# Attention and gated FFN on one core: a reordered head, and norms, turns and the last down product moved in the tail

## The diff under test

- The loads are put in another order. Three slices of 128 columns of the weights are loaded by themselves, and pair 0 is projected from them; the rest of the weights is split after that, its low halves by GpSimd. The slots and copies of x and w for later pairs are gone: PE reads the split tensors themselves.
- The first row maxima come ahead of pair 1's projections and of the FFN weights, which come between them. The x of batches 1 to 3 is turned and split in parts 1 to 3, and beta is added to it on VectorE in parts 2 to 4.
- In the last attention part two groups are turned instead of one, the first ahead of its steps. The sum inverse of the part before comes two additions sooner, its normalization after the additions.
- In the FFN groups, the last two groups' norms are taken one at a time, the second a group later. Some work is moved among the first groups. The last down product goes over four banks, hidden tile by hidden tile; its addition and statistics run in halves, and the output is written by ACT and DVE and stored in two pieces.

```diff
 (sync)
-            for b in range(B):
+            load_x(0)
+            for k, w in ((1, w_k), (0, w_q), (2, w_v)):
+                sp.dma_start(w_stage[k], w).then_inc(qkv_loaded[k], 16)
...
+            for b in range(1, B):
+                load_x(b)
...
 (gpsimd)
+            for at, k in enumerate((1, 0, 2)):
+                pool.wait_ge(w_high, at + 1)
+                pool.tensor_tensor(w_split[:, 1:, 2 * k + 1, :],
+                                   w_stage[k].rearrange("p (j n) -> p j n", n=128)[:, 1:, :],
+                                   w_split[:, 1:, 2 * k, :], ALU.subtract).then_inc(w_low, 1)
...
                 for g in range(GROUPS + 1):
+                    if g == 3:
+                        add_x(GROUPS - 2)
+                    if g in (4, 5):
+                        rstd_of(GROUPS - 6 + g, 1, 1)
+                    if g == 4:
+                        add_x(GROUPS - 1)
+                    if g >= 1:
+                        rstd_of(g - 1, 1, 2)
                     if g == 2:
                         rstd_of(GROUPS - 2, 2, 0)
-                    if g == 3:
-                        add_x(GROUPS - 2)
-                        add_x(GROUPS - 1)
-                    if g == 4:
-                        rstd_of(GROUPS - 2, 2, 1)
-                    if g >= 1:
-                        rstd_of(g - 1, 1, 2)
 (scalar)
+                if last:
+                    turn_kept(0)
                 for step in range(STEPS):
...
+                    if step == 7 and 1 <= p.number < B:
+                        split_x(p.number)
...
                 for g in range(GROUPS):
+                    if g >= 2:
+                        apply(g - 2, 2)
+                    if g in (3, 4):
+                        apply(GROUPS - 5 + g, 0)
                     silu(g, 0)
+                    if 1 <= g < GROUPS - 1:
+                        turn_kept(g + 1)
+                    if g in (4, 5):
+                        apply(GROUPS - 6 + g, 1)
+                    silu(g, 1)
                     if g == 0:
                         keep_sum(Pair(act, 0, LAST), last_spread, False)
...
 (tensor)
+            first_project(0, head_q, q_proj)
+            first_project(1, head_k, k_proj)
+            pe.wait_ge(q_high, 1)
+            pe.wait_ge(k_high, 1)
+            for m in range(6):
+                max_tiles(start, m, True)
...
+            project(w_split[:, 1, :, :], x0, 1, ring_of("K"), k_proj)
+            for m in range(6, HALF):
+                max_tiles(start, m, True)
+            turn_max(start, 0)
+            pe.wait_ge(row_max, HALF)
+            project_values(w0, x0, head_v)
+            pe.wait_ge(ffn_cast, 3)
+            turn_ffn(0)
...
+            project(w_split[:, 1, :, :], x0, 0, ring_of("Q"), q_proj)
+            pe.wait_ge(m_rows, 1)
+            turn_ffn(1)
+            pe.wait_ge(v_kept, 1)
+            turn_ffn(2)
...
+            project_values(w_split[:, 1, :, :], x0, ring_of("V"))
...
                 if m == 0 and not first:
...
+                    if 2 <= n.number <= B:
+                        pe.wait_ge(x_low, n.number)
                 if m == HALF:
...
+                    if n.number == LAST:
+                        pe.wait_ge(x1_low, 1)
...
+                if last:
+                    turn(0)
                 for step in range(STEPS):
...
                             turn_max((p, n)[old // KT], TURN_BEFORE[old])
+                            if old < KT and 1 <= p.number < B:
+                                turn_x(p.number)
...
                     if step == SPREAD_AT and last:
-                        turn(0)
+                        turn(1)
...
+            def last_down(g):
+                for j in range(HB):
+                    pe.wait_ge(h_ready, g * HB + max(j, 1) + 1)
+                    for t in range(GT):
+                        mm = pe.matmul(bank[t][:, 0:D], h_buf[g % 2][:, j * GROUP + t * 128:j * GROUP + (t + 1) * 128],
+                                       wd_t[:, j, :], start=j == 0, stop=j == HB - 1)
...
                 gate_up(0, 0)
+                gate_up(0, 1)
                 spread_sum(end, last_spread)
                 project_o(end.step(-1), beside)
-                gate_up(0, 1)
-                pe.wait_ge(y_added, LAST)
-                turn(1)
...
 (vector, last attention part)
+                turn_low(0)
...
                         if done == 8:
-                            turn_low(0)
-                        if done == 10:
                             invert(q)
-                        if done == 13:
-                            norm_o(q)
+                        if done == 9:
+                            turn_low(1)
+                norm_o(q)
                 split_sum(p, 0)
                 split_sum(p, 1)
 (vector, groups)
                 for g in range(GROUPS):
+                    if g == 2:
+                        norm_o(end)
                     hidden(g, 0)
-                    if g == 0:
-                        add_y(end.step(-1), beside)
-                        invert(end)
-                    if g + 1 < GROUPS:
+                    if 1 <= g < GROUPS - 1:
                         turn_low(g + 1)
-                    if g == 1:
-                        norm_o(end)
-                    if g == 4:
-                        stats_of(GROUPS - 1, 1)
...
-                    if g == 3:
-                        stats_of(GROUPS - 2, 1)
+                    if g in (3, 4):
+                        stats_of(GROUPS - 5 + g, 1)
                     hidden(g, 1)
+                    if g == 0:
+                        add_y(end.step(-1), beside)
                     hidden(g, 2)
-                add_x1(GROUPS - 1)
-                stats_of(GROUPS - 1, 2)
+                    if g == 0:
+                        invert(end)
+                last_out(GROUPS - 1)
```

More of the change, by code:

```diff
@@ L69, in attention_ffn_program @@
         w_split = sb("w_split", [128, PB, 6, 128], F16)
-        x_slot = sb("x_slot", [128, 2, S], F16)
-        w_slot = [sb(f"w_slot{s}", [128, 6, 128], F16) for s in range(2)]
+        sil_space = sb("sil_space", [128, GROUP], F32)
         wp_slot = [sb(f"wp_slot{s}", [128, D], F32) for s in range(2)]
@@ L135, in attention_ffn_program @@
         turned_ps = (bank[5], bank[7])
-        side = ps[:, 5 * 512:7 * 512]
-        x_ps = [ps[:, b % 2 * S:(b % 2 + 1) * S] for b in range(B)]
-        ffn_ps = [bank[k][:, 0:HIDDEN] for k in range(3)]
+        head_q, head_k, head_v = (ps[:, k * 512:(k + 2) * 512] for k in (2, 0, 6))
+        x_ps = [ps[:, (4 if b else 0) * 512:(6 if b else 2) * 512] for b in range(B)]
+        ffn_ps = [bank[k][:, 0:HIDDEN] for k in (4, 5, 6)]
         late = ps[:, 4 * 512:6 * 512]
@@ L164, in attention_ffn_program @@
         ffn_kept = sem("ffn_kept")
-        w_here = [sem(f"w_here{s}") for s in range(2)]
+        w0_loaded = sem("w0_loaded")
+        w0_high = sem("w0_high")
+        w0_low = sem("w0_low")
+        w_scaled = sem("w_scaled")
+        x_based = sem("x_based")
         wp_here = [sem(f"wp_here{s}") for s in range(2)]
-        x_here = sem("x_here")
         m_here = [sem(f"m_here{s}") for s in range(2)]
@@ L220, in attention_ffn_program @@
         out_ready = sem("out_ready")
+        last_ready = sem("last_ready")
         out_free = [sem(f"out_free{s}") for s in range(2)]
@@ L244, in attention_ffn_program @@
         SHARED = 3
+        BASE_FROM = B
         PREPARE_FROM = PB + 1
@@ L253, in prepare_step, with normed_once @@
             return None, None
+        def normed_once(g, k):
+            return GROUPS // 2 + g % 2 if k and g > GROUPS - 3 else g // 2 + 1
         def adds_to(step):
@@ L342, in _, with load_x @@
                 sp.sem_inc(out_free[s], 16)
-            for b in range(B):
+            def load_x(b):
                 sp.dma_start(x_tok[:, b * S:(b + 1) * S].rearrange("p (t d) -> p t d", d=D), x_t[b])\
                   .then_inc(x_loaded[b], 16)
[L347 to L355, removed]
+            load_x(0)
+            for k, w in ((1, w_k), (0, w_q), (2, w_v)):
+                sp.dma_start(w_stage[k], w).then_inc(qkv_loaded[k], 16)
+            for k, w in enumerate((w_gate, w_up)):
+                sp.dma_start(ffn_int[k].rearrange("p (j d) -> p j d", d=D), w.rearrange("(j p) d -> p j d", p=128))\
+                  .then_inc(ffn_loaded, 16)
+            sp.dma_start(ffn_int[2], w_down).then_inc(ffn_loaded, 16)
+            for vec, all_ in ((b_proj, b_all), (ln_gamma, gamma_all), (ln_beta, beta_all)):
+                sp.dma_start(all_[:, :], vec.rearrange("(a n) -> a n", a=1).to_broadcast([128, D]))\
+                  .then_inc(vec_loaded, 16)
+            for b in range(1, B):
+                load_x(b)
             def fetch_wp(m):
@@ L423, in _ @@
             spread_inverse(LAST)
[L425 to L431, removed]
+            for g in range(GROUPS - 1):
+                sp.wait_ge(out_ready, g + 1)
```

(164 more changed lines are left out.)

67 lines of the change are left out of this document (19 added, 48 removed).

## The computation

```python
q, k, v = (heads(x @ w) for w in (w_q, w_k, w_v))      # 16 heads of 64
p = softmax(q @ k.T * 64 ** -0.5)
y = (p @ v).reshape(4, 1024, 1024) @ w_proj + b_proj + x
y = layernorm(y, 1e-6) * ln_gamma + ln_beta
x = layernorm(x + y, 1e-5)
wg, wu, wd = w_gate / 127.0, w_up / 127.0, w_down / 127.0   # int32, hidden 384
h = silu(x @ wg.T) * (x @ wu.T)
out = layernorm(x + h @ wd.T, 1e-5)
```

## Baseline

| what | us |
|---|---|
| time, median of 3 (range) | 1343.98 (1342.69 to 1344.59) |
| the profiled execution: its own time | 1345.4 |
| the profiled execution: its span | 1343.6 |
| busy: PE, POOL, DVE, ACT | 1297.6, 1179.9, 1055.5, 822.2 |
| eight transposes of x in the head (L725), clock 1.00 | 1.94 |
| high half of x (L544), low half (L1002) | 1.02, 1.22 |
| one projection of 6 matmuls in the head (L739) | 2.72 |
| one row-max reduction (L1019), mean | 1.21 |
| four transposes of a turn in the tail (L932), on the chain | 0.44 |
| granted PE clock at 35 to 45 us, 55 to 65 us, 1290 to 1310 us | 0.50, 1.00, 0.83 |

### Profiler output for the unedited kernel

The page is one execution under the profiler, slowest core; times in us unless marked ns, Lnnn a source line. Parts: engine busy times, 40 slices in busy tenths (PEclk is TensorE's granted clock), DMA queues, the critical chain, the costliest instruction groups (busy, mean ns, idle before and its releaser), DMA issues.

```text
span 1343.6 us, 24147 instructions
## 1 busy us (share of the span) xinstructions
PE 1297.6 (97%) x9561; PEld 576.9 (43%) x9561; DVE 1055.5 (79%) x1061; ACT 822.2 (61%) x975; POOL 1179.9 (88%) x538
## 2 busy tenths in 40 slices
PE   4899999999999999999999999999999999999887
PEld 3334443444444434444444434444444444443465
DVE  4678777777888789877887798877878798888764
ACT  3466556665665666665665666665655766565544
POOL 6399999999999999999999999999999999999442
PEclk9799999999999999999999999999999999999989
DMA  5000000000000010000000010010010000000101
GB/s 154 7 10 25 25 25 25 17 26 25 25 25 25 25 26 22 20 25 25 25 25 25 26 25 17 10 40 25 25 25 26 25 25 18 10 19 19 35 25 40
DMA packets 45041, 35.85 MB, mean 27 GB/s; under 512 B 22400, under 2 KB 39936, under 8 KB 44928
## 3 DMA queue, kind: packets, MB, share of 16 engines
q1 hardware_dynamic: 43120, 31.94, 8.6%
q10 hardware_dynamic: 1808, 2.36, 0.6%
HBM read 23.33 MB, written 2.36 MB: 19 GB/s over the span
## 4 chain that ended last, share of the span: by engine, by line
PE 88%; POOL 5%; DVE 3%; DMA 1%; ACT 1%; issue 1%; SPq 0%; POOLq 0%; ACTq 0%; DVEq 0%
PE ps L830 31%; PE ps L810 22%; PE ps L790 8%; PE ps L815 7%; PE ps L739 6%; POOL prob_sum L477 4%; PE ps L849 4%; PE ps L746 3%; PE ps L953 2%; PE ps L944 2%; PE ps L841 1%; DVE tile_max L1019 1%; DMA sum_t<-row_sum 1%; DMA x_tok<-in_L_attn_x_dram 1%; DVE w_split L995 0%
## 5 line engine op out<-in xcount | busy, mean ns | idle before, releaser
L477 POOL TENSOR_TENSOR prob_sum<-prob_sum,probs 128x1024 f32<-128x1024 f32 (+1 forms) x384 | 976.0, 2542 | 55.1 <-POOL prob_sum L477 1.4
L1019 DVE TENSOR_REDUCE tile_max<-ps 128x2 f32<-128x1024 f32 x512 | 586.3, 1214 | 100.1 <-PE ps L790 99.0
L584 ACT ACTIVATE probs<-ps 128x1024 f32<-128x1024 f32 x512 | 523.8, 1023 | 54.9 <-PE ps L815 29.8
L830 PE MATMUL ps<-probs,v_slot 128*64 128x512 f32 x2048 | 456.7, 595 | 0.0
L830 PEld LDWEIGHTS ps<-probs,v_slot 128*64 128x64 f32 x2048 | 166.5, 137 | 242.7 <-issue 222.4
L790 PE MATMUL ps<-k_hi,q_hi 64*128 64x512 f16 x1024 | 195.8, 379 | 8.0 <-DVE tile_max L1019 7.8
L810 PE MATMUL ps<-q_hi,k_hi 64*128 64x512 f16 x1024 | 194.4, 376 | 0.6 <-ACT probs L584 0.5
L810 PE MATMUL ps<-q_lo,k_hi 64*128 64x512 f16 x1024 | 194.3, 376 | 0.0
L810 PE MATMUL ps<-q_hi,k_lo 64*128 64x512 f16 x1024 | 194.3, 376 | 0.0
L815 PE MATMUL ps<-m_tile,ones 64*128 64x512 f16 x1024 | 194.2, 376 | 0.0
L1041 DVE TENSOR_TENSOR sum_split<-prob_sum,sum_split 128x1024 f16<-128x1024 f32 x64 | 136.9, 2140 | 62.9 <-ACT sum_split L600 62.9
(11 more groups left out here) (90 smaller groups left out, 923.0 us busy)
## 6 DMA issues: line engine op xcount, KB each, us to landing
row_inv<-inv_dram SPq DMA_DIRECT2D x64, 256.0 KB, 3.9
w_slot<-w_split SPq DMA_DIRECT2D x31, 192.0 KB, 2.2
x_tok<-in_L_attn_x_dram SPq DMA_DIRECT2D x4, 512.0 KB, 14.1
x_slot<-x_split SPq DMA_DIRECT2D x4, 512.0 KB, 2.9
m_tile<-max_rows SPq DMA_DIRECT2D x128, 1.0 KB
wp_slot<-in_L_attn_w_proj_dram SPq DMA_DIRECT2D x32, 64.0 KB, 2.1
sum_t<-row_sum SPq DMA_DIRECT2D x128, 2.0 KB, 1.8
out_dram<-x_split SPq DMA_DIRECT2D x8, 256.0 KB, 2.3
```

What stands on the lines that cost most here:

```text
L477: pool.tensor_tensor(tot, a, probs[:, kt, heads, :], ALU.add).then_inc(summed, 1)
L584: act.activation(probs[:, step % KT, :, :], ring_of(f"S{step}").rearrange("p (h n) -> p h n", h=2), ACT.Exp).then_inc(exped, 1)
L830: mm = pe.matmul(o_ps[c][ROWS[h], :], v_slot[p.parity][:, kt, ROWS[h]], probs[:, kt, h, :], start=kt == 0, stop=kt == KT - 1)
L1019: dve.tensor_reduce(tile_max[m // HALF][:, at // 2::KT // 2, at % 2], couple_of(m).rearrange("p (h n) -> p h n", h=2), AX_X, ALU.max).then ...
```

## A guess before measuring

TensorE runs without a gap in the steady part, so only head and tail can shorten. Head net 10.5 and tail net 10.5 give 1344 - 21, with about 1 us for new waits: 1324 us, range 1316 to 1333.

## Timing with the edit

Faster: a run takes 1.5% less time than it did.

| | before | after |
|---|---|---|
| time, median (range) | 1343.5 (1342.69 to 1344.59, 4 runs) | 1323.57 (1322.5 to 1324.02, 4 runs) |
| span of the profiled execution | 1343.6 | 1322.2 |
| busy: PE, POOL, DVE, ACT | 1297.6, 1179.9, 1055.5, 822.2 | 1290.9, 1179.8, 1055.7, 825.0 |

The kernel is faster: the ratio of the times is 0.985, with a 95% interval of 0.9833 to 0.9867, about 20 us. The two profiled spans are 21.4 us apart. GpSimd and VectorE are busy as long as before, within 0.2 us; PE is busy 6.7 us less with the same 9561 matmuls, and the mean granted clock rose from 0.989 to 0.993: fewer of them ran at the low clock.

What follows compares the result with a forecast made beforehand.

Steps and rivals of the forecast that it cites:

- Head: Before the first attention part: x landing near 6 us, row maxima from 14, part start about 36.5 us; 14 us less.
- The last stretch: End of the head: V projection, turned FFN weights and three pair 1 projections, about 2.7 us each, last to about 36.5.
- Transposes of batches 1 to 3 inside parts 1 to 3: Attention parts 1 to 3: transposes return on the bounding engine, about 0.9 us each, splits may stall; 3.5 us back.
- The VectorE queue holding the parts: Parts 1 to 5 and tail: in-order queue delays row maxima and hidden tiles, 3 to 4 us per part; 1347 us; slower 0.03.
- The turn ahead of the last part: Front of the last attention part: its first row-max tile is held for a copy and a low part; about 2 us back.
- The first wait filled and its slow clock gone: Tail, PE's 3.6 us wait for split sums: a second gate/up fills it, slow clock behind mostly goes; about 6 us gained.
- Norms a group later: Last FFN groups: takes half of the 4.0 us wait and of the slow down product behind it; about 3.5 us gained.
- Last down product over four banks, output in halves: Kernel end: last down leaves 1 us behind the last hidden tile; with halves for statistics and output, about 3 us gained.

## Afterwards

### Why the prediction was right, and where two of its terms missed

The kernel took 1323.57 us, 20 us less than before. The main cause is that the work around the steady attention parts was reordered so that TensorE waits less, about half at the head and half at the tail: with the new head and the old tail the kernel took 1333.64 us. At the head the new order of work, which begins with short slices of the weights, is the larger part: with x queued behind the whole weights and landing at 9.8 us, nearly as late as before (10.1 us), the first attention part began at 39.2 us in place of 50.6 us.

- **Head, 14 us forecast; 15.3 us measured.** Landing near 6 us was forecast; it was 5.28 us. The row maxima were to begin at about 14 us and to need 12 us; they ran from 14.6 to 26.8 us. The last stretch was to take 10.5 us and took 8.6, so that the first part started at 35.36 us and not at 36.5: one of its projections ran among the row maxima, and the last one took 1.50 us, not 2.7, since the granted clock was 0.50 from 16 to 30 us but 1.00 from 33 us on. Executions with the same head vary here by 0.9 us, so a part of this closeness is luck. Two things were not seen. The first split waited for the weight slices, which landed at 7.24 us, and not for x. And ScalarE's queue also issued the loads: with nine more of them on it, x landed just as early, but ScalarE's first split came 2.8 us later and the kernel took 1326.29 us.
- **Transposes of batches 1 to 3 inside parts 1 to 3, 3.5 us back.** Right. From one copy of the values to the next it takes 39.16 us in these three parts, where the kernel before took 37.99 us: 1.17 us each, of which the chain of waits gives 1.02 us to the eight transposes. From part 0 to the last, 3.8 us of the head's gain went back.
- **The VectorE queue holding the parts, the way to the other side.** It did not come. Part 4, which has a beta addition on VectorE but no transpose, took 37.99 us as before, and so did part 5. Its price was also added up wrongly: 3 to 4 us in each of five parts, put on 1324 us, give 1339 to 1344 us and not 1347.
- **The turn ahead of the last part, 2 us back.** This step failed. (A turn is the transposing of one FFN group's input, with its copy and its low part.) TensorE does stand still at that point for 1.6 us and then has the turn's 0.4 us, but the part ends when the sums of the probabilities are ready on GpSimd and VectorE. With the turns in their old places the last part was only 0.2 us shorter from the output product ahead of it to the product that finishes the sums, and TensorE waited 1.7 us for the sums in place of 0.7 us.
- **The first wait filled and its slow clock gone, 6 us.** Over-sized, by nearly as much. From the output product ahead of the last part to the product that finishes its sums, 40.3 us became 39.9; from there to the first gate product of group 1, 7.45 us became 3.73. Together 4.15 us. The forecast's 6 less 2 is nearly the same sum, from two wrong terms: that is luck. What carries it is what TensorE has to do behind the sums. With the turns in their old places, and the second gate product still moved ahead, the kernel took 1329.05 us, as the turn of group 1 waited for a bank and the granted clock fell to 0.66. The slow clock behind this wait was not to be counted on: with the new head and the old tail TensorE waited 3.7 us there as well and the clock stayed at 1.00, yet the end of group 3's down product came no sooner for it.
- **Norms a group later, 3.5 us.** Right in mechanism, a little large: with the norms of the last two groups taken together again the kernel took 1325.84 us, 2.3 us more, or 2.9 between the two profiled executions once the earlier start of that tail is allowed for. The wait of the down product was 4.2 us and the product took 5.12 us; with the norms apart, 1.69 us and 2.94 us. A wait of 1.4 us appeared at the next group instead.
- **Last down product over four banks, output in halves, 3 us.** Right: in one piece the kernel took 1326.25 us, 2.7 us more.

The pieces that were undone one by one in the tail cost 2.3, 5.5 and 2.7 us, together 10.5 us, against 10.1 us for the whole tail. That they meet so closely is partly luck. The four runs of one kernel lie 0.7 to 4.1 us apart; against the kernel before on the same chip the same pieces come to about 4, 7 and 3 us, and the whole tail to about 12; and undoing the turns alone makes an order that the kernel before did not have either.

### What to carry to other kernels

A wait of one engine is worth removing only up to what the next one allows: before charging a stall to the time, find which engine ends the stretch, since here 2 us of TensorE standing still cost 0.2 us while sums on other queues set the end. In a head, put first what the first products need (a slice of a weight, not the whole), and keep load issues off the queue of the engine that has the first work. A matmul engine's wait can have a second price in the clock behind it (a down product behind a wait of 4.2 us took 5.1 us in place of 2.9), so filling a wait with later work can be worth more than the wait. Not every wait has that price, and on a stretch that another engine ends it need not reach the end.

### What the runs showed of the hardware

- Issuing loads took ScalarE's own queue: nine more, at about 0.5 us each and 2.56 us for the last, moved its table load from 2.11 to 8.77 us, the start of the first attention part by 1.6 us and the median time by 2.7 us. The transfer of x landed at 5.4 us with the weights on the other queue and at 5.3 us with them behind it on its own. The Trainium skill's page "DMA: Bandwidth & Descriptors", section "Issuing engines are not separate DMA queues", says that transfers from several engines run on the same 16 DMA engines and interleave, and that starting them from several engines only saves sequencer time. The landing agrees with it, and here that sequencer time, not the transfers, was the price. The kernel before agrees too: there the three whole weights were issued from 0.74 us on, from the other engine, and x landed only at 10.13 us.
- Behind a wait of 4.24 us the down product took 5.12 us; behind one of 1.69 us it took 2.94 us, at a granted clock of 1.00. A wait of 3.64 us in the kernel before was followed by an output product of 2.93 us, one of 3.72 us at the same place, with the new head, by one of 2.05 us at a granted clock of 1.00. With waits of 1.7, 1.3 and 1.8 us in a row, with a spreading and an output product between the first two and a turn between the last two, the clock from 1255 to 1265 us was 0.66, a mean between its two levels of 1.2 and 2.4 GHz. So the length of a single wait did not tell here whether the clock would fall, and waits about as long as two that did no harm (1.69 and 1.43 us, with 7.3 us between them) did harm close together. The Trainium skill's page "TensorE: Matmul & The Clock Gate", section "What's actually happening", says that the throttled state is the default and activity releases it; that agrees with the slow products standing behind waits, and with the first transposes of the head, which took 1.94 us where later ones took 1.02.
